# Gate rows by TensorE instead of through DRAM, with scans and key matrices ordered ahead of the query taps

## The edit

The 32 rows of gates stay on chip. For each of the 8 tiles of 4 heads, TensorE multiplies them with a column of the identity, broadcast over 128 columns, which writes each chosen row to all partitions of a PSUM bank (four products of 32x128 with 32x128). The scan reads that bank and writes `Gam`. Banks 7 and 6 alternate, so product i+2 waits for scan i. The store, the four reads and the DRAM tensor are gone. The banks of the key products are exchanged. In the list of steps the transposed gates are now copied before the second pair of key taps; all scans and `prepk` steps and the first value projection come before `taps 4`, and the last pair of query products, `qkv 6`, comes after `taps 4` and `silu 4`.

```diff
--- before.py
+++ after.py
@@ -156,7 +156,8 @@
 FIRST_PART = 20
 PARTS = ((0, 4, 6), (4, 8, 2), (8, 12, 6), (12, 16, 2), (16, 20, 6), (20, 24, 3), (24, 28, 5), (28, 32, 6))
 HBANK = tuple(3 if f % 2 and 4 < f < 16 else 7 for f in range(FIRST_PART)) + (2,) * (EF * FC - FIRST_PART)
-KBANK = (7, 6, 0, 1)
+KBANK = (0, 1, 7, 6)
+GBANK = (7, 6)
 QBANK = (2, 3, 4, 5, 2, 3, 2, 3) + (4, 5) * (HV // 2)
 
 
@@ -182,10 +183,12 @@
 
     order = [(name,) for name in "gn gz gzT gx gT".split()]
 
-    order += [("gba",), ("qkv", 0), ("xt0",), ("gab",), ("qkv", 2), ("taps", 0), ("gg",), ("gr",), ("silu", 0), ("qkv", 4), ("gc",)]
-    order += [("taps", 2), ("gcT",), ("ssq", 0), ("silu", 2), ("cz", 0), ("taps", 4), ("ssq", 2), ("sz", 0), ("scan", 0), ("scan", 1), ("gfe",), ("gam",)]
-    order += [("keys", 0), ("keys", 1), ("stat", 0), ("keys", 2), ("keys", 3), ("prepk", 0), ("qkv", 6), ("silu", 4), ("cz", 1)]
-    order += [("sz", 1), ("qv", 8), ("qvb", 8), ("vtap", 8), ("scan", 2), ("scan", 3), ("prepk", 1), ("prepk", 2), ("prepk", 3), ("qv", 9), ("qvb", 9), ("vtap", 9)]
+    order += [("gba",), ("qkv", 0), ("xt0",), ("gab",), ("qkv", 2), ("taps", 0), ("gg",), ("gr",), ("silu", 0), ("gc",), ("gcT",)]
+    order += [("gate", 0), ("gate", 1), ("taps", 2), ("ssq", 0), ("silu", 2), ("scan", 0), ("gate", 2), ("scan", 1), ("gate", 3), ("ssq", 2), ("keys", 0)]
+    order += [("gfe",), ("gam",), ("scan", 2), ("gate", 4), ("scan", 3), ("gate", 5), ("stat", 0), ("keys", 1), ("qkv", 4)]
+    order += [("scan", 4), ("gate", 6), ("scan", 5), ("gate", 7), ("prepk", 0), ("cz", 0), ("sz", 0), ("scan", 6), ("scan", 7), ("keys", 2), ("keys", 3), ("prepk", 1)]
+    order += [("cz", 1), ("sz", 1), ("prepk", 2), ("prepk", 3), ("qv", 8), ("qvb", 8), ("vtap", 8), ("taps", 4), ("silu", 4), ("qkv", 6)]
+    order += [("qv", 9), ("qvb", 9), ("vtap", 9)]
     order += [("taps", 6), ("rows",), ("gpick",), ("silu", 6), ("prepq", 0)] + ffn(1) + [("prepq", 1), ("qv", 10)] + ffn(1) + [("qvb", 10), ("vtap", 10), ("ssq", 4)]
     order += ffn(1) + [("qv", 11), ("ssq", 6)] + ffn(1) + [("qvb", 11), ("vtap", 11)] + ffn(1) + [("sub", 0), ("qv", 12)] + ffn(1) + [("qvb", 12), ("vtap", 12)] + ffn(2)
     order += [("stat", 1), ("sub", 1), ("facc", 0), ("prepq", 2), ("rr",), ("qv", 13)] + ffn(1) + [("qvb", 13), ("vtap", 13)] + ffn(2) + [("sub", 2), ("facc", 1), ("qv", 14)]
@@ -216,7 +219,7 @@
 
 def build(nc, x_in, w_last, out, weights, scratch, totals):
 
-    scrq, scrk, scrm, scrg, scrn, scrx, scrw = scratch
+    scrq, scrk, scrm, scrn, scrx, scrw = scratch
     x_v = x_in.rearrange("(t p) d -> p t d", p=P)
     out_v = out.rearrange("(t p) d -> p t d", p=P)
     with ExitStack() as ctx:
@@ -313,7 +316,7 @@
         eG = cut([3, NT, HV])
         lf = cut([NT, EF]); pf = cut([NT, EF]); mrf = cut([NT, EF + 6]); wf = cut([NT, EF]); red4 = cut([NT]); rec4 = cut([NT])
         wfT = cut([S], parts=EF)
-        gT = cut([P], parts=NT * HV)
+        gT = gate_rows = cut([P], parts=NT * HV)
         sse = cut([NT, 8]); rr = cut([NT, 8]); rk2 = cut([NT, HK]); rq2 = cut([NT, HK]); rqs = cut([NT, HK]); rn = cut([NT, HK])
         nlam = cut([NT, HV]); lamD = cut([NT, HV]); ng0 = cut([NT, HV]); so8 = cut([HV]); rc8 = cut([HV])
         XT = cut([NT, HV, P]); NTr = cut([NT, HV, P]); QKD = cut([NT, HV, P])
@@ -347,13 +350,13 @@
         wr = lf; wt1 = wfT
 
         names = """x_in w_front w_latent w_rope w_route w_gu0 w_gu1 w_gu2 w_down0 w_down1 w_attn w_half w_late
-            d_w0 d_w1 d_ws d_wb0 d_wb1 d_wb2 d_wb3 d_wb4 d_wb5 d_wb6 d_gs d_gr0 d_gr1 d_gr2 d_gr3 d_n0 d_n1 d_blk d_xs0 d_xs1 d_xt d_xu
+            d_w0 d_w1 d_ws d_wb0 d_wb1 d_wb2 d_wb3 d_wb4 d_wb5 d_wb6 d_n0 d_n1 d_blk d_xs0 d_xs1 d_xt d_xu
             g_init setup_v setup_a out_ready out_dma
             v_link v_var g_rstd v_xn p_xnT a_xnT p_q p_lat v_q v_k v_lat p_latT v_latT p_k p_v a_v
             v_lvar g_lrstd a_lexp v_lsfc v_w0 p_w0T v_wt g_link g_qs3 v_ks3 d_scrq d_scrk d_q d_k
             p_gate p_up a_sg v_t g_hid p_down p_max v_max v_nm p_mT v_nmt v_nm3 d_scrm d_m d_m2
             p_score a_p p_o v_os p_nd v_rd v_att p_acc v_x1 g_xt""".split()
-        late_names = """v_var1 g_rstd1 v_xn1 v_z p_xn1T a_xn1T p_zT a_zT p_ba a_eb v_ab a_eab a_sp v_g p_gc a_eG v_gT
+        late_names = """v_var1 g_rstd1 v_xn1 v_z p_xn1T a_xn1T p_zT a_zT p_ba a_eb v_ab a_eab a_sp v_g p_gc a_eG v_gT p_decay
             p_rf v_lm a_fe v_wf p_wfT v_wfT p_qkv a_cv v_tap v_cv a_qkv p_qv a_vw g_tap a_vT a_sq p_ss v_sse g_rr v_st v_scan a_gam p_kk v_nt p_kq v_qk
             v_sub p_z a_sz p_vt a_vb p_inv v_inv a_inv v_tr g_z
             p_w v_R p_o1 a_o1 p_kt v_kd p_dl a_u p_o2 v_o p_s v_S g_so v_so v_sr g_rc v_core p_ct a_ct p_wout
@@ -456,13 +459,6 @@
 
                 def scratch_blocks(scr, offset, count):
                     return bass.AP(tensor=scr.tensor, offset=offset, ap=[[BS, BS], [NB * BS * BS, count], [1, BS]])
-
-                sp_.wait_ge(*s["v_gT"].at(1))
-                sp_.dma_start(scrg, gT).then_inc(*s["d_gs"].up16)
-                sp_.wait_ge(*s["d_gs"].at(16))
-                for c in range(NT):
-                    part = bass.AP(tensor=scrg.tensor, offset=c * HV * P, ap=[[0, P], [1, HV * P]])
-                    sp_.dma_start(Gam[:, 2 * c:2 * c + 2, :].rearrange("p a b -> p (a b)"), part).then_inc(*s[f"d_gr{c}"].up16)
 
                 halves = [slice(P // 2 * pair, P // 2 * pair + P // 2) for pair in range(2)]
                 for pair in range(2):
@@ -732,6 +728,15 @@
                     mm(bk[:, 64:96], W["ones"][:], g2, start=True, stop=True)
                     tr(bk[0:32, 128:256], g2).then_inc(*s["p_gc"].up)
 
+                def gates(i):
+
+                    need("v_gT", 1)
+                    bk = after(*((("a_eb", 1), ("v_lm", 1))[i] if i < 2 else ("v_scan", i - 1)), GBANK[i % 2])
+                    for j in range(4):
+                        row = W["ident"][0:NT * HV, 4 * i + j:4 * i + j + 1].broadcast_to((NT * HV, P))
+                        last = mm(bk[:, j * P:(j + 1) * P], row, gate_rows, start=True, stop=True)
+                    last.then_inc(*s["p_decay"].up)
+
                 def wfT_():
                     pe.wait_ge(*s["v_wf"].at(1))
                     bk = after("v_qk", 3, 0)
@@ -751,7 +756,7 @@
                 def keys(c):
 
                     need("a_qkv", HK)
-                    bk = after(*(("a_eb", 1), ("v_lm", 1), ("a_eG", 1), ("v_sse", 1))[c], KBANK[c])
+                    bk = after(*(("a_eG", 1), ("v_sse", 1), ("v_scan", 7), ("v_scan", 8))[c], KBANK[c])
                     for h in range(HK):
                         keys = qkT[:, h, c * P:(c + 1) * P]
                         last = mm(bk[:, h * P:(h + 1) * P], keys, keys, start=True, stop=True)
@@ -760,7 +765,7 @@
                 def prepq(c):
 
                     need("a_qkv", 2 * HK)
-                    bk = after(*(("v_nt", 3), ("v_nt", 4), ("v_qk", 1), ("v_qk", 2))[c], c % 2)
+                    bk = after(*(("v_nt", 1), ("v_nt", 2), ("v_qk", 1), ("v_qk", 2))[c], c % 2)
                     for h in range(HK):
                         last = mm(bk[:, h * P:(h + 1) * P], qkT[:, h, c * P:(c + 1) * P], qkT[:, HK + h, c * P:(c + 1) * P],
                                   start=True, stop=True)
@@ -902,7 +907,7 @@
                     e, k = f // FC, f % FC
                     if f == 0:
                         need("a_xn1T", 1)
-                        need("v_nt", 1)
+                        need("v_nt", 3)
                     elif f == FIRST_PART:
                         need("v_inv", INV_V * NT)
                     elif HBANK[f] in HBANK[:f]:
@@ -920,7 +925,7 @@
                     first, end, o = PARTS[part]
                     pe.wait_ge(*s["a_gh"].at(f + 1))
                     if f == first:
-                        need(*(("v_nt", 2), ("v_cv", 7), ("v_fo", 4), ("v_fo", 8), ("v_fo", 12), ("v_inv", INV_V * NT), ("v_o", 2 * NT),
+                        need(*(("v_nt", 4), ("v_cv", 7), ("v_fo", 4), ("v_fo", 8), ("v_fo", 12), ("v_inv", INV_V * NT), ("v_o", 2 * NT),
                                ("v_h", NT))[part])
                     for t in range(NT):
                         last = mm(bank[o][:, t * P:(t + 1) * P], GH[:, f % 2, t * P:(t + 1) * P],
@@ -975,7 +980,7 @@
 
                 return {"qkv": qkv, "qv": qv, "ssq": ssq, "keys": keys, "prepq": prepq, "cz": cz, "cv": cv, "inv": inv, "fh": ffn_hid, "fo": ffn_out, "sw": sw, "kt": kt, "ct": ct,
                          "so1": so1, "sdl": sdl, "so2": so2, "ss": ss, "swo": swo, "h2": h2, "h4": h4, "h5": h5, "moe1": moe1, "mw": moe_weights,
-                         "gc": gc, "wfT": wfT_, "gT": gT, "gr": gr, "gzT": gzT,
+                         "gc": gc, "gate": gates, "wfT": wfT_, "gT": gT, "gr": gr, "gzT": gzT,
                          "gba": gba,
                          "down1": down1, "moe1_last": lambda: down1(PR1 - 1)}
 
@@ -1639,11 +1644,10 @@
```

(10 more changed lines are left out.)

## The program it belongs to

```python
g = -jnp.exp(A_log) * jax.nn.softplus(a + dt_bias)          # one gate per token and head, 8 heads
mixed = jax.nn.silu(causal_dwconv(mixed, conv_w))           # 4 taps over q, k, v
q, k, v = jnp.split(mixed, [KEY_DIM, 2 * KEY_DIM], axis=-1)
k = k * jax.lax.rsqrt(jnp.sum(k * k, -1, keepdims=True) + EPS)

def step(S, inp):                                           # over the tokens
    qt, kt, vt, gt, bt = inp
    S = S * jnp.exp(gt)[..., None, None]
    kv = jnp.einsum('bhk,bhkv->bhv', kt, S)
    delta = (vt - kv) * bt[..., None]
    S = S + jnp.einsum('bhk,bhv->bhkv', kt, delta)
    return S, jnp.einsum('bhk,bhkv->bhv', qt, S)
```

## The kernel as it stood

| | before |
|---|---|
| median of 3 runs | 385.49 us (385.12 to 386.77) |
| span of the profiled execution, slowest core | 384.5 us |
| VectorE busy over the span | 255.4 us (66%) |
| TensorE busy over the span | 316.7 us (82%) |
| chain that ended last | PE 50%, DVE 31%, issue 6%, ACT 5%, DMA 5% |
| broadcast reads of the gates, issue to landing | 8.4 us (median of 4) |
| one scan of 128x512, mean of four (4.57 us) | 1.14 us |
| one tap pass of 128x511, mean | 0.74 us |
| ScalarE copy of a first product, 128x512 | 0.69 us |

### One profiled run, no edit

The page is one execution under the profiler, slowest core; times in us unless marked ns, Lnnn a source line. Parts: engine busy times, 40 slices in busy tenths (PEclk is TensorE's granted clock), DMA queues, the critical chain, the costliest instruction groups (busy, mean ns, idle before and its releaser), DMA issues.

```text
span 384.5 us, 5417 instructions; the slowest of 8 cores (374.1 to 384.5 us)
## 1 busy us (share of the span) xinstructions
PE 316.7 (82%) x1967; PEld 205.9 (54%) x1967; DVE 255.4 (66%) x757; ACT 151.6 (39%) x278; POOL 86.7 (23%) x71
## 2 busy tenths in 40 slices
PE   0378789977999986994449995959998999999995
PEld 0333234434743333574117764635887979877764
DVE  2569576887812576587999999921287677554663
ACT  1022111111067621582685663684234252533541
POOL 2440032323400005000034588220021212131000
PEclk9998689999599998687858999895999899999999
DMA  7986678121030000016140021150100000011001
GB/s 179 313 283 189 151 188 223 45 67 50 0 113 4 2 2 1 0 22 200 25 86 0 3 66 43 63 103 8 48 2 0 2 2 3 0 56 55 2 0 28
DMA packets 19623, 25.22 MB, mean 66 GB/s; under 512 B 10004, under 2 KB 14060, under 8 KB 19340
## 3 DMA queue, kind: packets, MB, share of 16 engines
q1 hardware_dynamic: 17020, 14.18, 14.5%
q10 hardware_dynamic: 2576, 10.70, 8.9%
HBM read 21.85 MB, written 3.01 MB: 65 GB/s over the span
## 4 chain that ended last, share of the span: by engine, by line
PE 50%; DVE 31%; issue 6%; ACT 5%; DMA 5%; POOL 2%; POOLq 0%; SPq 0%; DVEq 0%; ACTq 0%
PE bank L914 4%; PE bank L495 4%; PE bank L568 4%; DVE bank L1471 4%; DVE arena L1705 3%; PE bank L926 3%; DVE arena L1708 3%; PE bank L626 3%; DVE arena L1675 2%; DVE arena L1645 2%; PE bank L555 2%; DMA arena<-in_x 2%; DVE tick L379 2%; DVE arena L1634 2%; PE bank L560 2%
## 5 line engine op out<-in xcount | busy, mean ns | idle before, releaser
L926 PEld LDWEIGHTS bank<-wring,arena 128*128 128x128 f32 x256 | 34.9, 199 | 15.2 <-issue 13.5
L1269 POOL TENSOR_TENSOR arena<-arena 128x511 f32<-128x511 f32 (+2 forms) x24 | 27.9, 1164 | 66.6 <-ACT arena L1105 65.4
L914 PE MATMUL bank<-arena,wring 128*128 128x512 f32 x64 | 37.4, 669 | 1.0 <-ACT arena L1191 1.0
L1191 ACT ACTIVATE arena<-bank,w_small 128x512 f32<-128x512 f32 x32 | 22.0, 688 | 35.8 <-PE bank L914 35.7
L926 PE MATMUL bank<-wring,arena 128*128 128x128 f32 x256 | 35.0, 283 | 0.0
L495 PE MATMUL bank<-w_front,arena 128*128 128x128 f32 (+2 forms) x79 | 14.6, 322 | 23.9 <-DVE arena L1374 14.8
L1247 POOL TENSOR_TENSOR arena<-arena 128x512 f32<-128x512 f32 x16 | 20.4, 1272 | 58.0 <-PE bank L568 33.8
L1045 ACT ACTIVATE arena<-bank 128x512 f32<-128x512 f32 (+1 forms) x48 | 21.9, 532 | 25.3 <-PE bank L614 25.1
L1031 ACT ACTIVATE arena<-bank 128x512 f32<-128x512 f32 x17 | 10.2, 598 | 53.1 <-PE bank L555 50.6
L1471 DVE CUSTOM_DVE_ANT_0 bank<-bank,arena 128x128 f32<-128x128 f32 (+3 forms) x64 | 29.9, 507 | 0.0
L495 PEld LDWEIGHTS bank<-w_front,arena 128*128 128x128 f32 (+2 forms) x79 | 9.6, 144 | 27.7 <-issue 21.1
(11 more groups left out here) (294 smaller groups left out, 629.2 us busy)
## 6 DMA issues: line engine op xcount, KB each, us to landing
arena<-scrw SPq DMA_DIRECT2D x32, 128.0 KB, 3.8
wring<-in_w_last ACTq DMA_DIRECT2D x6, 512.0 KB, 3.4
arena<-scrg SPq DMA_DIRECT2D x4, 512.0 KB, 8.4
w_Wqkvz<-in_Wqkvz ACTq DMA_DIRECT2D x1, 1536.0 KB
arena<-in_gu ACTq DMA_DIRECT2D x1, 1152.0 KB, 14.1
wring<-in_w_last SPq DMA_DIRECT2D x2, 512.0 KB, 5.4
arena<-scrq SPq DMA_DIRECT2D x4, 192.0 KB, 5.2
arena<-scrk SPq DMA_DIRECT2D x4, 192.0 KB, 5.3
```

What stands on the lines that cost most here:

```text
L914: mm(bank[HBANK[f]][:, :], wring[:, e % 2, k * P:(k + 1) * P], xn1T, start=True, stop=True).then_inc(*s["p_fh"].up)
L926: last = mm(bank[o][:, t * P:(t + 1) * P], GH[:, f % 2, t * P:(t + 1) * P], wring[:, e % 2, FC * P + k * D:FC * P + (k + 1) * D], start=(f ...
L1269: tt(v[:, k:S], v[:, k:S], TAP[3 * (m % 2) + k - 1][:, 0:S - k], ALU.add).then_inc(*s["g_tap"].up)
```

## A guess before measuring

The prediction took VectorE to set the pace up to the substitution: 4.8 us of waits added, 3.8 removed, some 1 us slower, plus 0.7 us for low clock. It forecast 387.2 us, range 383.0 to 392.0.

## Measured

Change in run time: +2.8%.

The changed kernel takes 397.41 us (median of 5 runs, 394.54 to 411.29) beside 385.12 us (median of 5). The ratio is 1.0279 with a 95% interval of 1.0233 to 1.0325: slower by 2.8%, about 10.7 us.

The account below looks back on a forecast made before the run.

Parts of the forecast that it names:

- VectorE sets the pace: Between the second key taps and the substitution VectorE is busy except one 3.83 us hole, so only its idle time counts.
- The 3.83 us of waiting for the gates from DRAM: VectorE's hole in front of the first scan, ended by the gates' DRAM read; the change was to remove it.
- The wait before the last query taps: The product needs a bank freed by earlier taps, copied by ScalarE behind silus and squares; VectorE stands about 2.4 us.
- The copy of the transposed gates: It now stands right behind the gates' own products; a new wait, estimated at 0.6 us.
- the price of the low clock: Where TensorE's clock stays at 0.50, scans wait perhaps 1 to 3 us more; 0.7 us taken as likeliest.
- The duration of a gate tile: Eight TensorE instructions like a gate tile's take 2.08 us at clock 0.50, about 1 us at full clock.
- 1.8 us plus the 0.7 us: Forecast waits: about 0.9 us at key statistics, about 0.9 us at the fifth gate product, 0.7 us for low clock.
- the key statistics: They wait for sums of squares, 2.22 us on TensorE, now behind four gate products: about 0.9 us.
- the fifth tile's scan: The fifth gate product stands behind the sums of squares on TensorE: a wait of about 0.9 us.
- 4.8 us: Sum of the new VectorE waits added, against 3.8 us removed: some 1 us slower.
- bringing the key matrices forward: The key matrices' blocks are already there when VectorE reaches the substitution, so having them earlier earns nothing by itself.

## Review

### Why the prediction was wrong

The main cause of the measured outcome: the products that spread the gates stand in TensorE's queue together with the sums of squares and the key products, and TensorE ran through nearly all of them at half its clock. On the slowest core it was busy for 24.00 of 24.00 us from 164 to 188 us at a granted clock of 0.50, and VectorE's scans and key statistics waited 13.15 us for it, where the gates' way through DRAM had cost one wait of 3.83 us. Neither half does it alone. With the new order of steps but the gates through DRAM as before, the clock also stood at 0.50, for 13.7 to 20.5 us on every core, and VectorE waited neither for the sums of squares nor for the key products. With the gate products at full clock the wait all but went: padded from 32 to 128 rows of the array they are as many instructions and as many columns, and in that one program a core at full clock waited 1.8 us and a core at half clock 9.1 us. Counted from the end of the second layer's normalisation to the start of the substitution, VectorE's solve of the 31 dependent steps (this span is the stretch below), the five cores whose clock rose at the first gate products took 52.1 to 53.7 us, the three that stayed at half clock for 20 us took 59.0 to 59.7 us; the changed kernel took 62.5 to 64.6 us, the kernel before 49.0 to 51.5 us.

Point by point:

- VectorE sets the pace, so that only its idle time counts: right for the kernel before, and right as a way to count, since VectorE's work was the same, the substitution started without a wait for data, and what followed it took 182.2 us beside 181.5 us. In the changed kernel TensorE set the pace of this stretch.
- The 3.83 us of waiting for the gates from DRAM goes: right. It was 1.5 to 4.2 us by core.
- The wait before the last query taps, forecast at 2.4 us: 2.31 us. ScalarE's copy stands behind two silus and two squares, as was read from the rows.
- The copy of the transposed gates, forecast at 0.6 us: 1.10 us, 0.73 to 1.47 us by core.
- The step that failed is the price of the low clock: "where the clock stays at 0.50, scans wait for it, perhaps 1 to 3 us more. I take 0.7 us for the likeliest case." The duration of a gate tile, the eight TensorE instructions for four heads, was about right at each clock (1.89 us measured at half, 0.97 us at full, forecast 2.08 and about 1). What was wrong is how long the clock stays down, and how that adds up. The forecast treated the low clock as a surcharge on a sum worked out at full clock. In fact all eight cores were at 0.50 from the first tile to the next 128x512 products, more than 20 us. On the slowest core TensorE then worked for 27.8 us on end from the first tile to the last, while VectorE had 14 us of work between its copy of the gates and the last two scans. So the doubled time of tiles, sums and key products came out as waits: 13.15 us at scans and key statistics, where 1.8 us plus the 0.7 us had been put.
- At full clock the sum came out, in part by luck. No core of the changed kernel shows it. The core nearest to it ran the 128-row products and two extra 128x512 products, with the clock full through all gate products: 0.73 us at the copy (forecast 0.6), 0.46 at the key statistics (0.9), 1.21 at the fifth tile's scan (0.9) and 2.31 at the query taps (2.4), 4.71 us in all where 4.8 us were forecast. Two terms missed by 0.3 to 0.4 us, in opposite directions. Its stretch took 51.6 us, so at full clock too the change would have gained nothing, as was forecast.
- The new order by itself, with the gates through DRAM, cost 2.7 us (ratio 1.0071, 1.0041 to 1.0101). So bringing the key matrices forward earned nothing by itself, as was forecast. The gate products in the old order cost 3.9% (1.0333 to 1.0441). Both parts are slower alone, the second by far.

The Trainium skill, page "TensorE: Matmul & The Clock Gate", section "Part 1: The HAM clock gate (the "warmup" mystery)", says that the throttled state is the default and that activity releases it. The trace shows its two levels, 0.50 and 1.00, but here more than 20 us of unbroken activity did not release it. The same page's section "HAM oscillation — how this bites in real kernels" lays the loss of the clock to gaps in which TensorE is idle. That is not what took it here: with 32 rows and two extra 128x512 products the clock fell from 1.00 to 0.50 at 168 us on a core whose TensorE had been idle for 0.09 us since 163 us.

Some things stay open. What in this work keeps the clock down is only known in part: the rows in use bear on it, but with 128 rows and two extra products four of eight cores still fell to 0.50 for about 10 us. Why five of eight cores rose with 128 rows and three did not was not tried. And the added rows hold zeros, so nothing is known of rows that hold data.

### What to carry to other kernels

Before work is moved to TensorE, work out the whole queue of the stretch that it goes to at 1.2 GHz, not only the new instruction, and do it even if the granted clock there is higher now: it was 0.79 on the slowest core here before the change and 0.50 after. If TensorE then has more work than the engine that waits for it, the half clock is no surcharge but the new limit. Being busy is no protection, since this stretch was busy throughout. Work that a DMA does in the shadow of VectorE costs only what sticks out, here 1.5 to 4.2 us by core; compare a replacement with that and not with the 8.4 us of the transfer.

### What the runs showed of the hardware that was not expected

- In the changed kernel TensorE stayed at 0.50 for over 20 us without an idle gap, on all eight cores, in products of 32 rows, one-column sums and 128-column products. With seven extra 128x512 products among them it was no better: 0.50 from 170 to 194 us on core 7.
- With gate products of 128 rows, 96 of them zeros, five of eight cores rose to 1.00 within the first pair of tiles; in the changed kernel, with 32 rows, none of eight did before the next 128x512 products.
- In the kernel with 128-row gate products the cores differed by up to 7.6 us in this stretch (52.1 and 59.7 us), in one execution of one program; the granted clock is the difference that the traces show.
